# Key weight gate, ternary passes, masks, bias products and one transpose copy moved in a windowed attention block

**Trace summary.** How to read it: one execution, slowest core, us unless ns; L and a number is a source line. 1 busy time by engine, 2 the same in 40 slices (tenths; PEclk the granted TensorE clock), 3 DMA queues, 4 the chain that set the end, 5 groups by cost and what they waited for, 6 DMA issues and landing times.

```text
span 675.5 us, 11728 instructions; the slowest of 8 cores (666.8 to 675.5 us)
## 1 busy us (share of the span) xinstructions
PE 636.6 (94%) x3906; PEld 297.3 (44%) x3906; DVE 435.9 (65%) x535; ACT 374.3 (55%) x1418; POOL 87.6 (13%) x52
## 2 busy tenths in 40 slices
PE   1888996799999999999999999999999999999997
PEld 1343443344444444444444444444444444455544
DVE  6247766986676666676656666667666755566663
ACT  3454565655555555656555555555656555565573
POOL 1004000421111001111111110111011111111110
PEclk9999897999999999999999999999999999999999
DMA  9999988687455654546552665544463433333533
GB/s 194 205 222 250 158 108 194 155 216 154 126 141 141 157 141 128 98 122 115 133 140 79 156 141 141 141 98 130 109 131 89 100 80 95 93 96 103 145 82 94
DMA packets 130091, 91.19 MB, mean 135 GB/s; under 512 B 107888, under 2 KB 116464, under 8 KB 130032
## 3 DMA queue, kind: packets, MB, share of 16 engines
q1 hardware_dynamic: 121584, 82.05, 48.4%
q0 software_dynamic: 8448, 8.39, 8.9%
HBM read 55.82 MB, written 16.78 MB: 107 GB/s over the span
## 4 chain that ended last, share of the span: by engine, by line
PE 78%; DMA 10%; ACT 4%; DVE 3%; issue 3%; POOL 1%; SPq 0%; DVEq 0%; ACTq 0%; POOLq 0%
PE p_p L311 15%; PE p_p L336 15%; PE p_f L463 14%; PE p_f L478 14%; PE p_p L293 13%; DMA wk_b<-wk 3%; ACT sm L394 3%; PE p_a L424 3%; PE p_s L364 3%; DMA wq_b<-wq 2%; DMA x<-x 2%; DMA xnt<-wft 2%; DMA et<-en 1%; DVE sm L379 1%; DVE en L407 1%
## 5 line engine op out<-in xcount | busy, mean ns | idle before, releaser
L394 ACT ACTIVATE sm<-sm,nmx 122x128 f32<-122x128 f32 x544 | 210.7, 392 | 18.6 <-DVE nmx L386 18.6
L490 POOL TENSOR_TENSOR xr<-xr,brow 128x1024 f32<-128x1024 f32 x32 | 75.4, 2358 | 510.5 <-DMA xr<-x 445.9
L311 PE MATMUL p_p<-xnt,wk_b 128*128 128x494 bf16 (+1 forms) x576 | 124.9, 364 | 3.7 <-DMA wk_b<-wk 3.7
L293 PE MATMUL p_p<-xnt,wq_b 128*128 128x488 bf16 (+1 forms) x576 | 123.6, 362 | 4.9 <-DMA wq_b<-wq 2.4
L336 PE MATMUL p_p<-wv_b,xnt 128*128 128x512 bf16 x544 | 123.5, 380 | 1.5 <-DVE brow L561 1.5
L301 ACT ACTIVATE qt<-p_p,bq 128x488 bf16<-128x488 f32 (+1 forms) x72 | 46.0, 639 | 130.5 <-PE p_p L293 130.5
L463 PE MATMUL p_f<-wft_b,xnt 128*128 128x512 bf16 x496 | 114.1, 384 | 2.1 <-DVE xr L495 2.1
L478 PE MATMUL p_f<-wo_b,att 128*128 128x512 bf16 x496 | 113.0, 379 | 0.5 <-ACT att L441 0.3
L394 ACT ACTIVATION_READ_ACCUMULATOR sm<-sm,nmx 122x1 f32 x544 | 104.6, 192 | 0.0
L379 DVE TENSOR_TENSOR sm<-p_s,mk_sb 122x1024 f32<-122x1024 f32 x68 | 82.9, 1219 | 32.7 <-PE p_s L364 32.7
L349 ACT CAST v<-p_p 128x512 bf16<-128x512 f32 x68 | 39.0, 575 | 100.4 <-PE p_p L336 100.4
(11 more groups left out here) (62 smaller groups left out, 279.6 us busy)
## 6 DMA issues: line engine op xcount, KB each, us to landing
xr<-x SPq DMA_DIRECT2D x32, 512.0 KB, 4.6
x<-x SPq DMA_DIRECT2D x31, 512.0 KB, 4.4
out<-xr SPq DMA_DIRECT2D x31, 512.0 KB, 3.3
wq_b<-wq POOLq DMA_DIRECT2D x4, 512.0 KB, 14.8
wk_b<-wk POOLq DMA_DIRECT2D x4, 512.0 KB, 11.4
xr<-wft SPq DMA_DIRECT2D x4, 512.0 KB, 8.5
wv_b<-wv POOLq DMA_DIRECT2D x4, 512.0 KB, 21.1
wo_b<-wo POOLq DMA_DIRECT2D x4, 512.0 KB, 32.6
```

What stands on the lines that cost most here:

```text
L293: q.do("tensor", lambda e, k=k: e.matmul(bank[:, 0:m], w_b["wq"][:, k * H + 128 * c:k * H + 128 * c + 128], rows_of(b, k, BQ * b + 3, m), ...
L311: q.do("tensor", lambda e, k=k: e.matmul(bank[:, 0:m], w_b["wk"][:, k * H + 128 * c:k * H + 128 * c + 128], rows_of(b, k, BQ * b, m), star ...
L394: q.do("scalar", lambda e, h=h: e.activation(sm[hf][0:TQ, KW * h:KW * h + KW], sm[hf][0:TQ, KW * h:KW * h + KW], AF.Exp, bias=nmx[hf][0:TQ ...
L490: q.do("gpsimd", lambda e: e.tensor_tensor(xr[t % NR][:, :], xr[t % NR][:, :], brow[:, :], ALU.add), ("xrb", t))
```

**Old kernel.**

| what | before |
|---|---|
| median of 3 runs | 677.96 us (674.39 to 679.91) |
| the profiled execution's own time | 677.06 us |
| its span on the slowest core (core 3) | 675.5 us |
| spans of all cores | 666.8 to 675.5 us |
| TensorE busy | 636.6 us, 94% |
| VectorE busy | 435.9 us, 65% |
| ScalarE busy | 374.3 us, 55% |
| TensorE, 60 to 80 us of the span | 16.30 us busy, granted clock 0.83 |
| TensorE, 100 to 120 us | 14.75 us busy, granted clock 0.83 |
| TensorE, 120 to 140 us | 16.60 us busy, granted clock 1.00 |
| TensorE, 160 to 180 us | 20.00 us busy, granted clock 1.00 |

**Task.**

```python
xn = layernorm(x)
q, k, v = xn @ w_q + b_q, xn @ w_k + b_k, xn @ w_v + b_v     # 16 heads
idx = arange(s)[:, None] + (arange(7) - 3)                   # positions outside are masked
attn = softmax(einsum('bhsd,bhskd->bhsk', q, k[idx]) / 8)
att = einsum('bhsk,bhskd->bhsd', attn, v[idx])
scale = max(mean(abs(W)), 1e-5)
T = clip(round(W / scale), -1, 1)                            # ternary FFN weight
out = x + (att @ w_o + b_o) + xn @ (T * scale).T
```

**Change tried.** The masks have a load of their own, issued after the FFN weight blocks. The gate ahead of the second key half waits for FFN block 2 instead of 4. The bias forms are made after `normalise(3)`. The transposes of input 6 are copied by VectorE. The ternary passes are all listed before the loop, three of them ahead of `weights(0, 1)`; `weights(0, 0)` comes after `mask_max(0, 1)`. Normalising input 8 and the statistics of input 9 go from step 1 to before the loop and to step 0. The load of the output bias and three loads of residual rows go ahead of the second transpose of window 0, and the two bias products (`bias_half`) go from the end of step 1 to ahead of its second scores.

```diff
         def constant_load():
             q.dma("sync", "cb", lambda e: e.dma_start(bias[:, :], bias_h[:, :]), "bias")
+
+        def mask_load():
             q.dma("sync", "cm", lambda e: e.dma_start(mk[:, :], mk_h[:, :]), "mk")
...
-        def xn_by_pe(r, *blocks):
+        def xn_by_pe(r, *blocks, by="scalar"):
...
-                q.need("scalar", ("txn", r))
-                q.do("scalar", lambda e, b=b: e.copy(
+                q.need(by, ("txn", r))
+                copy = (lambda e: e.copy) if by == "scalar" else (lambda e: e.tensor_copy)
+                q.do(by, lambda e, b=b: copy(e)(
...
-        bias_forms()
         normalise(3)
+        bias_forms()
...
         for k in range(8):
             wf_load(k)
-        q.need("gpsimd", ("wf", 4))
+        mask_load()
+        q.need("gpsimd", ("wf", 2))
         weight_load("wk", 1)
...
-        xn_by_pe(6, 1)
+        xn_by_pe(6, 1, by="vector")
         xn_by_pe(7, 1)
...
         some_terns(1, 2)
         stats(8)
-        some_terns(2, 4)
+        some_terns(2, 5)
...
         rstd(8)
-        weights(0, 0)
         k_job(1, 2, "scalar")
         scores(0, 1)
         mask_max(0, 1)
-        some_terns(4, 6)
+        weights(0, 0)
+        layer_norm_step(0)
+        some_terns(5, 8)
...
         e_transpose(0, 0)
+
+        q.need("sync", "wft")
+        q.dma("sync", "bo", lambda e: e.dma_start(brow[:, :], bo_h[:, :]), "bo")
+        for k in range(3):
+            xr_load(k)
         e_transpose(0, 1)
...
                 mask_max(n, 0)
-                if s == 0:
-                    some_terns(6, 7)
-                if s == 1:
-                    layer_norm_step(0)
-                    stats(stats_of_step(1))
-                    rstd(stats_of_step(1))
                 v_job(n, 0)
...
                     k_job(1, 7, "scalar")
+                if s == 1:
+                    bias_half(0)
+                    bias_half(1)
                 if not qk:
                     output_step(s)
                 scores(n, 1)
...
-            if after is not None and s >= 1:
+            if after is not None:
                 stats(after)
...
-            if s == 0:
-                some_terns(7, 8)
...
-            if after is not None and s >= 1:
+            if after is not None:
                 rstd(after)
...
-            if s == 0:
-                q.need("sync", "wft")
-                q.dma("sync", "bo", lambda e: e.dma_start(brow[:, :], bo_h[:, :]), "bo")
-                for k in range(3):
-                    xr_load(k)
             if t == 0:
-                bias_row()
                 xr_bias(0)
```

More of the change, by code:

```diff
@@ L564, in bias_half, with stats_of_step, layer_norm_step @@
             q.point["brow"] = q.point[("pev", n)]
-        def bias_row():
-            bias_half(0)
-            bias_half(1)
+        def stats_of_step(s):
+            b = 2 + s // BW
+            r = first_tile(b) + 1 + s % BW if b < NB else NL
+            return r if b < NB and r <= last_tile(b) else None
+        def layer_norm_step(s):
+            b, r = 2 + s // BW, stats_of_step(s)
+            if r is not None:
+                normalise(r)
+                if s % BW == 0:
+                    xn_by_dma(b, r - 1)
+                xn_by_dma(b, r)
+                if r + NX < NL:
+                    x_load(r + NX)
         x_load(0)
@@ L588, in build_program @@
             xn_by_pe(r - 1, 0)
+        normalise(3)
         bias_forms()
-        normalise(3)
         xn_by_pe(3, 0, 1)
```

**Forecast.** TensorE, almost never idle from about 140 us, was taken as the bound; the change acts on its waits in the start-up and first two windows. 3.5 + 1 + 2 us, plus about 1 us from the clock, were taken as 8: 670 us, between 663 and 677.

**Effect.** New time over old: 1.0028, so close to no change.

The change makes the kernel slower by 0.28%: 678.59 us against 677.42 us, medians of 20 runs each, ratio 1.0028 with a 95% interval of 1.0017 to 1.0039. About 8 us less had been forecast. The profiled execution took 678.08 us, its slowest core (core 7) 676.4 us.

The account below looks back on a forecast made before the run.

Parts of the forecast that it names:

- the bias products filling a gap: Before window 2's waiting scores: two bias products, 3.63 us on TensorE, fill the 5.2 us mask-addition wait; 3.5 us won.
- the first output: TensorE's 1.9 us wait ahead of the second FFN product for the first output: 1 us won, output bias ready earlier.
- the key weight and the start-up: Start-up: 2 us won, 1.5 us from the earlier key load and 0.5 us from mask load and input 6 copy.
- the clock: TensorE's clock falls less, about 1 us more won; the clock loss at the key matmuls probably stays.
- its way to the slow side: Earlier key load delays FFN blocks, late ternary passes hold the second attention transpose: 6 us lost, 684 us; chance 0.09.
- Masks, bias forms and the copy of input 6: Start-up: mask load and copy of input 6 leave the way to the first products, 0.5 us won.
- The key half: Second key weight half: gate two FFN blocks earlier starts the load an estimated 2.6 us sooner; 1.5 us won.
- Both waits: TensorE's waits carrying the sum: 3.7 us for the second key half, 5.2 us before the scores for the mask addition.

**Why the prediction was wrong.**

**What the sum left out, and the main cause.** The prediction added up shorter waits of TensorE: 3.5 us from the bias products filling a gap, 1 us at the first output, 2 us at the key weight and the start-up, and 1 us from the clock; these 7.5 us were taken as 8. It had no term for the Sync engine's queue, on which the moved transfers go out. The change puts two transposes of input rows with a load (they go along with the normalisation of input 8) and four loads of 512 KB ahead of the transposes of window 0's attention weights, which TensorE needs next. TensorE's wait for those transposes rose from 2.3 to 10.5 us in the mean of the cores, and the stretch that holds it, from the second scores of window 1 to the first of window 2, from 3.5 to 12.0 us. That is the main cause of the miss: 8.5 us, where the forecast was missed by about 9. It was shown by moving the transfers. With all of them put behind these transposes and all else as changed, the stretch was 3.1 us and the kernel took 0.9975 of the time before instead of 1.0028. With only the four loads behind, the wait was 4.6 us and the time 0.9975; with only the input transposes and their load behind, 8.3 us and 0.9994.

The prediction did name the bias load ahead of the second transpose, but only as the end of its way to the slow side, behind delayed blocks of the FFN weight and late ternary passes, at 684 us with a chance of 0.09. TensorE did not wait for those blocks: the product on their sum ran at 60.26 us on the slowest core, at 60.42 before. Nor did the last ternary pass hold the bias load: it ended at 90.90 us there, the load was issued at 93.21, and on every core the pass ended first. The place of the transfers was enough: with VectorE's order left as changed, moving them alone took the lost stretch back.

How much of this is the order of the queue and how much the sharing of the DMA engines was not separated, since moving a transfer changes both. On the slowest core the two transposes were issued 2.7 and 3.1 us after their data were ready, and the second took 9.63 us to land, where the fastest of the same kernel took 3.0 us. The Trainium skill, in "DMA: Bandwidth & Descriptors" (Two DMAs through the same engine are not ordered), says that descriptors of one queue of one DMA engine start in order. The late landing behind four loads fits that, but does not prove it. The same page of the Trainium skill (Issuing engines are not separate DMA queues) has transfers from all engines run on the same 16 DMA engines and interleave, so a load taken from Sync's queue to another engine's would still share them; no run here shows that.

**The other edits cost something by themselves.** With the moved transfers and the bias products back where they were before the change, TensorE's wait for window 0's transposes was 0.9 us, and yet the kernel took 1.0034 (1.0019 to 1.0050) of the time before. So the gate, the masks, the bias forms, the copy and the order on VectorE lose about 2 us together, where the prediction counted a gain; the transfers ahead of the transposes then used up what the early bias products won. Which of these edits costs the 2 us stays open.

**The step on the bias products was right.** It was said that their 3.63 us would fill the gap before the waiting scores. They do: the scores start right behind them with no wait, and the stretch from window 2's to window 3's scores is 4.0 us shorter in the mean. Two kernels that differ in nothing but the bias load and these products show it without the waits for transposes: 18.3 us with both early and 22.6 with both as before, and in time 1.0006 and 1.0034, with intervals that just touch. That the output bias comes earlier was worth about what was said: on the slowest core the wait for the first output fell from 1.9 to 1.2 us, the one of 1.5 us for the bias row is gone, and the stretch after is 1.7 us shorter in the mean.

**Masks, bias forms and the copy of input 6** were put at 0.5 us. TensorE's wait for the copied inputs fell from 1.58 to 1.25 us on every core. The first scores start 0.7 us earlier in the changed kernel, but at 61.6 to 62.7 us in the kernels that share these edits, against 62.3 before, so more than the 0.33 us is not shown.

**The key half did not come earlier.** 1.5 us were counted for opening the gate two blocks earlier. The load was issued 3.5 us earlier in the mean (46.9 us, 50.4 before; 2.6 us had been estimated), but the products that need it started at 66.6 us, about 66.1 before. TensorE's wait rose from 1.7 to 2.9 us in the mean, of which 0.7 us is that TensorE got there earlier. The gate itself is not refuted: with it alone put back to block 4 those products started at 68.2 us and the kernel took 1.0052 instead of 1.0028, about the 1.5 us counted, though the intervals just touch. What else in the change took this back is not settled: the mask load, which now follows the FFN blocks, was not put back alone, and one profiled execution of each kernel gives waits of 0 to 5.7 us on single cores.

**The clock had the wrong sign.** About 1 us was counted for a clock that falls less. It fell more: from 100 to 120 us the granted clock was 0.80 in the mean of the cores, 0.91 before, and from 60 to 80 us 0.95, 0.98 before.

**Both waits were priced on one core.** The 3.7 us for the key half and the 5.2 us before the scores are those of the slowest core in the profile before; the means over its eight cores are 1.7 and 2.7 us.

**Why putting the transfers elsewhere did not bring the 8 us.** Directly behind window 0's transposes they held those of window 1 (4.5 us on the slowest core, total 0.9975). With only the bias load there and the rest behind window 1's transposes, a late input transpose held VectorE's next normalisation, and through it the scores (6.0 us, total 1.0006). In each place tried, the 4 us won at the bias products were mostly paid for by a wait for a transfer.

**What to carry to other kernels.**

When a load is moved to an earlier point, look at the queue it goes out on as at an engine: write down what stands behind it, who waits for that, and how long the issues and landings there take, and put it into the sum as a term. An edit that fills a gap on the busiest engine wins only if what it needs early does not displace what that engine needs earlier still. And a gate opened earlier is worth only what the trace shows the transfer to land earlier, not what it is issued earlier. A wait that is to be priced is read on all cores, not on the slowest of one execution.

**What the hardware showed that was not expected.**

Issuing a DMA transpose took 1.22 us where the queue was quiet. The first attention transpose of the changed kernel, behind two input transposes and a load, took 6.4 to 7.6 us to issue on the eight cores. With those three put behind it, and the weight loads running as before, it took 1.5 to 2.7 us. Here, then, transfers ahead on the queue held the issuing engine itself, and with it all that is listed behind.

A standstill of TensorE costs more than its length. Behind 6.81 us of waiting, 16 value products took 5.95 us instead of 3.63; the granted clock was 0.59 from 106.4 to 112.2 us, so mostly the lower of its two levels (1.2 and 2.4 GHz), and 1.00 after that. Behind 4.32 us of waiting for the key half 40 matmuls took 10.94 us, where the same 40 took 8.49 on the four cores that had waited 1.2 to 2.2 us.
